# Three expert groups instead of two, with results of the first group finished beside the second's tiles

**Trace summary.** One profiled execution on the slowest core, in us unless ns is written; L12 is line 12 of the kernel. 1 busy time (PEld: TensorE's weight loads), 2 busy tenths in 40 slices (PEclk: granted clock), 3 DMA queues, 4 the chain that ended last, 5 costly groups with the idle time before them and its releaser, 6 DMA issues. The chain is left out here.

```text
span 1794.5 us, 39125 instructions
## 1 busy us (share of the span) xinstructions
PE 1443.7 (80%) x13356; PEld 1028.2 (57%) x13356; DVE 1136.2 (63%) x3165; ACT 866.6 (48%) x2103; POOL 872.6 (49%) x1291
## 2 busy tenths in 40 slices
PE   5886899699959995999599869976996876998532
PEld 3454467556745774577457746763665565776321
DVE  5654777677677767776777677766776533333543
ACT  2441487148615851585267426733771543664210
POOL 5661564355455545553655365526653003444664
PEclk7556799889978996999699969987997897999765
DMA  4940000100000001000100000000000001221221
GB/s 149 409 152 19 24 20 6 32 19 19 17 21 19 19 20 36 1 20 19 36 6 15 19 30 17 4 19 12 2 2 13 17 1 32 59 59 49 65 59 48
DMA packets 59921, 71.16 MB, mean 40 GB/s; under 512 B 9168, under 2 KB 50128, under 8 KB 59600
## 3 DMA queue, kind: packets, MB, share of 16 engines
q1 hardware_dynamic: 51408, 58.18, 9.5%
q0 software_dynamic: 4096, 8.40, 1.5%
q10 hardware_dynamic: 4224, 2.10, 0.4%
HBM read 31.15 MB, written 37.49 MB: 38 GB/s over the span
## 5 line engine op out<-in xcount | busy, mean ns | idle before, releaser
L527 POOL TENSOR_TENSOR pwin<-probT,second_sb 128x256 f32<-128x256 f32 x256 | 163.3, 638 | 462.3 <-issue 391.8
L934 ACT ACTIVATE prob<-psa,negmax 128x384 f32<-128x384 f32 (+3 forms) x512 | 266.9, 526 | 80.4 <-DVE negmax L1125 71.2
L660 PE MATMUL psa<-first_sb,prob 128*128 128x128 f32 x1280 | 262.0, 306 | 44.1 <-ACT probT L954 26.4
L1125 DVE TENSOR_REDUCE negmax<-psa 128x1 f32<-128x384 f32 (+3 forms) x512 | 251.4, 491 | 17.5
L1121 DVE TENSOR_TENSOR psa<-psa,corr 128x144 f32<-128x144 f32 (+1 forms) x512 | 157.4, 308 | 131.0 <-PE psa L647 124.3
L660 PEld LDWEIGHTS psa<-first_sb,prob 128*128 128x128 f32 x1280 | 154.1, 152 | 127.7 <-issue 100.2
L511 POOL TENSOR_TENSOR corr<-cN,second_sb 128x288 f32<-128x288 f32 (+1 forms) x256 | 200.8, 785 | 8.5 <-DVE cN L1289 7.5
L519 POOL TENSOR_TENSOR corr<-corr,second_sb 128x256 f32<-128x256 f32 x256 | 186.6, 730 | 18.8
L954 ACT ACTIVATE probT<-psa 128x128 f32<-128x128 f32 (+3 forms) x256 | 112.1, 438 | 169.3 <-PE psa L660 169.0
L748 PE MATMUL psb<-k,q 128*128 128x128 f32 (+3 forms) x512 | 187.8, 450 | 5.1 <-DVE q L1292 4.8
L770 PE MATMUL psb<-p1T,v 128*128 128x128 f32 x1280 | 187.5, 277 | 0.1
(11 more groups left out here) (211 smaller groups left out, 2548.8 us busy)
## 6 DMA issues: line engine op xcount, KB each, us to landing
sent<-x SPq DMA_DIRECT2D x37, 512.0 KB, 12.5
qk_parts<-p SPq DMA_DIRECT2D x16, 384.0 KB, 2.9
qs<-qk_parts SPq DMA_DIRECT2D x192, 32.0 KB
ks<-qk_parts SPq DMA_DIRECT2D x192, 32.0 KB
ks<-sent SPq DMA_DIRECT2D x78, 64.0 KB, 1.7
sent<-ks SPq DMA_DIRECT2D x78, 64.0 KB, 1.6
we_sb<-in_we SPq DMA_DIRECT2D x1, 4352.0 KB, 17.0
x_sb<-in_x SPq DMA_DIRECT2D x8, 256.0 KB, 2.7
```

What stands on the lines that cost most here:

```text
L527: ins = pool.tensor_tensor(pwin[:, p % HELD, :, 0:P], probT[:, p % HELD, :, t, :], nearT[:, 0:P].unsqueeze(1).broadcast_to([P, 2, P]), ALU ...
L660: ins = pe.transpose(psa[:, TB, P * j:P * j + P], prob[:, u // 2 % 2, u % 2, P * j:P * j + P], ident[:])
L934: act.activation(prob[:, u // 2 % 2, u % 2, 0:n], scores_at(u)[:, 0:n], ACT.Exp, bias=negmax[:, u // 2, u % 2:u % 2 + 1]).then_inc(exp_don ...
L1125: dve.tensor_reduce(negmax[:, u // 2, u % 2:u % 2 + 1], scores_at(u)[:, 0:n], AX.X, ALU.max, negate=True).then_inc(max_ready, 1)
```

**Starting point.**

- time, median of 3: 1801.45 us (1801.37 to 1802.97)
- profiled execution, own time: 1796.49 us
- span of the profiled execution: 1794.5 us
- PE busy: 1443.7 us (80%)
- VectorE (DVE) busy: 1136.2 us (63%)
- GpSimd (POOL) busy: 872.6 us (49%)
- ScalarE (ACT) busy: 866.6 us (48%)
- PE busy in 1520 to 1660 us: 131.31 of 140 us
- PE busy in 1750 to 1794 us: 9.01 of 44 us

**Computes.**

```python
logits = xt @ Wg.T
scores = softmax(logits, axis=-1)
w, idx = top_k(scores, 2)
w = w / (w.sum(axis=-1, keepdims=True) + 1e-20)
cw = zeros((T, E)).at[arange(T)[:, None], idx].add(w)
h = silu(einsum('td,ehd->teh', xt, W1)) * einsum('td,ehd->teh', xt, W3)
out = einsum('teh,edh->ted', h, W2)
y = einsum('te,ted->td', cw, out)
...
x = layernorm(x + y)
```

**Modification.** Batches form three groups, 0-3, 4-6 and 7, of 39, 31 and 15 tiles. The last part now has the tiles of groups 0 and 1, and the steps of batch 7's attention are spread among them by new turn orders. The results of batches 0 to 3 are placed among the tiles of group 1, one batch every 20 steps; those of batches 4 to 7 stay in the tail beside the 15 tiles of group 2. The issue of the gathers is a step of its own, `mfetch`, apart from the sums (`mgather`), and steps of following batches overlap: a batch begins 16 (or 20) places after the one before it, its last step is at place 28. `res_c` moves to another part of the on-chip memory, the padding of `gg` is zeroed once, and the turn orders of the main loop change in places.

```diff
-GROUPS = [list(range(NB - 1)), [NB - 1]]
+GROUPS = [[0, 1, 2, 3], [4, 5, 6], [7]]
...
+SPACING = 20
...
 TENSOR_LAST = """
-    b4 a1 b121 a191"""
+    b4 a4 b2 a2 b2 a13 b1 a3 b1 a3 b1 a3 b6 a3 b3 a1 b3 a2 b3 a3 b2 a3 b1 a2 b1 a1 b1 a2 b1 a1 b1 a1 b1 a2 b1 a5 b1
...
+    a1 b2 a3 b2 a1 b3 a2 b3 a1 b3 a4 b3 a4 b3 a5 b1 a6 b4 a13 b5 a1 b1 a25 b5 a62"""
...
 POOL_TAIL = """
-    a4 b7 a8 b6 a8 b6 a8 b6 a8 b6 a8 b9 a8 b8 a10"""
+    a12 b4 a1 b1 a1 b2 a5 b3 a2 b3 a3 b3 a1 b3 a1 b29 a20"""
...
-        def combine(g):
-
-            steps = []
-            for b in GROUPS[g]:
-                steps += [("mgather", (b, t)) for t in range(TT)] + [("mln1", (b, i)) for i in LN] + [("mout", b)]
-            return [(g, step) for step in steps]
+        def results(bs, spacing):
+
+            at = [0, 3, 6, 9, 11, 14, 17, 20, 22, 24, 26, 28]
+            placed = []
+            for k, b in enumerate(bs):
+                steps = [("mfetch", (b, t)) for t in range(TT)] + [("mgather", (b, t)) for t in range(TT)]
+                steps += [("mln1", (b, i)) for i in LN] + [("mout", b)]
+                placed += [(p + spacing * k, (0, step)) for p, step in zip(at, steps)]
+            return sorted(placed, key=lambda p: p[0])
+
+        def combine(bs):
+
+            return [step for _, step in results(bs, 16)]
+
+        def beside(steps, bs):
+
+            steps = list(steps)
+            for k, (at, step) in enumerate(results(bs, SPACING)):
+                steps.insert(min(at + k + 6, len(steps)), step)
+            return steps
...
-            interleave(tiles(0), [(NB - 1, s) for s in steps_b], step_m, step_b, last)
-            interleave(combine(0) + combine(1), tiles(1), step_m, step_m, tail)
+            ahead, final = list(range(len(GROUPS) - 1)), len(GROUPS) - 1
+            late = tiles(0)
+            for g in ahead[1:]:
+                late += beside(tiles(g), GROUPS[g - 1])
+            interleave([(c, s) for c, s in late], [(NB - 1, s) for s in steps_b], step_m, step_b, last)
+            interleave([(c, s) for c, s in combine(GROUPS[final - 1] + GROUPS[final])], tiles(final), step_m, step_m, tail)
...
-                if kind == "mgather":
+                if kind == "mfetch":
 
                     b, t = i
+                    g = GROUP_OF[b]
                     if b == GROUPS[g][0] and t == 0:
                         for k in range(YT_BUFS):
                             pool.wait_ge(made_out[k], 16 * ((END_TILE[g] + YT_BUFS - 1 - k) // YT_BUFS))
```

More of the change, by code:

```diff
@@ L67 @@
 FOUND = 8
+SPACING = 20
 WE = 2 * HF + P * len(KT)
 TENSOR_ORDER = """
[L73 to L76, removed]
+    a2 b5 a8 b1 a7 b1 a2 b1 a2 b2 a2 b2 a3 b2 a2 b2 a2 b1 a4 b3 a3 b3 a4 b3 a5 b3 a9 b1 a1 b1 a1 b1 a5 b2 a2 b4 a4
+    b3 a5 b4 a1 b1 a1 b2 a1 b1 a1 b1 a2 b3 a3 b3 a1 b2 a1 b1 a2 b3 a2 b2 a2 b1 a2 b6 a1 b1 a1 b2 a1 b3 a4 b3 a1 b3
+    a2 b3 a1 b3 a3 b6 a1 b1 a1 b2 a1 b3 a3 b2 a1 b1 a4 b1 a1 b2 a2 b2 a5 b2 a2 b4 a2 b1 a2 b1 a5 b1 a2 b1 a2 b1 a9
+    b6 a2 b5 a6"""
 TENSOR_LAST = """
-    b4 a1 b121 a191"""
+    b4 a4 b2 a2 b2 a13 b1 a3 b1 a3 b1 a3 b6 a3 b3 a1 b3 a2 b3 a3 b2 a3 b1 a2 b1 a1 b1 a2 b1 a1 b1 a1 b1 a2 b1 a5 b1
+    a1 b1 a3 b1 a3 b1 a1 b1 a8 b1 a3 b3 a2 b2 a1 b1 a3 b3 a2 b1 a1 b2 a2 b1 a1 b3 a1 b1 a1 b1 a3 b1 a1 b2 a1 b1 a1
+    b1 a1 b1 a1 b1 a2 b2 a3 b2 a3 b1 a6 b1 a1 b1 a2 b1 a2 b2 a2 b1 a1 b3 a2 b2 a5 b2 a2 b1 a4 b1 a2 b2 a2 b1 a2 b1
+    a1 b2 a3 b2 a1 b3 a2 b3 a1 b3 a4 b3 a4 b3 a5 b1 a6 b4 a13 b5 a1 b1 a25 b5 a62"""
 TENSOR_TAIL = """
@@ L81 @@
 SCALAR_ORDER = """
-    b3 a2 b2 a12 b2 a5 b1 a12 b9 a2 b3 a4 b1 a1 b1 a4 b2 a5 b2 a3 b1 a1 b1 a4 b1 a1 b1 a4 b4 a5 b2 a4 b4 a3 b2 a1 b2
-    a1 b3 a3 b1 a1 b3 a1 b2 a2 b1 a2 b4 a3 b1 a1 b1 a3 b3 a1 b3 a3 b2 a1 b4 a1 b5 a3 b1 a1 b2 a1 b3 a3 b1 a1 b4 a4
-    b1 a1 b3 a2 b1 a2 b1 a4 b1 a1 b1 a3 b2 a4 b2 a1 b1 a1 b1 a3 b3 a1 b3 a4 b4 a5 b4 a6 b10 a9"""
+    b3 a2 b2 a13 b2 a5 b1 a11 b9 a2 b3 a4 b1 a1 b1 a4 b2 a5 b2 a3 b1 a1 b1 a4 b1 a1 b1 a4 b4 a5 b2 a3 b2 a1 b2 a3 b2
+    a1 b2 a1 b3 a3 b1 a1 b5 a1 b1 a4 b4 a2 b1 a1 b1 a1 b2 a3 b3 a1 b1 a1 b6 a3 b6 a5 b6 a3 b6 a2 b6 a4 b4 a1 b2 a4
@@ L85 @@
+    b3 a4 b1 a1 b2 a4 b4 a5 b4 a19 b10 a9"""
 SCALAR_LAST = """
-    b120 a190"""
+    b2 a25 b12 a3 b2 a1 b2 a2 b6 a3 b2 a1 b1 a2 b1 a1 b1 a3 b3 a3 b1 a2 b1 a1 b1 a3 b1 a5 b2 a4 b1 a3 b2 a9 b1 a3 b5
+    a3 b1 a2 b2 a1 b1 a2 b2 a1 b3 a3 b4 a5 b2 a1 b3 a3 b3 a3 b1 a2 b2 a4 b1 a6 b2 a3 b3 a3 b1 a2 b5 a6 b1 a2 b2 a3
+    b1 a3 b1 a1 b2 a4 b3 a3 b1 a1 b6 a3 b1 a1 b1 a3 b4 a9 b4 a18 b9 a4 b1 a83"""
 SCALAR_TAIL = """
-    b13 a8 b6 a8 b6 a8 b6 a8 b6 a8 b7 a8 b4 a16"""
+    b7 a17 b16 a12 b25 a19"""
@@ L89 @@
 POOL_ORDER = """
-    b1 a2 b3 a145 b119 a6 b10 a7"""
+    a1 b1 a1 b3 a139 b119 a12 b10 a7"""
 POOL_LAST = """
-    a1 b127 a186"""
+    a166 b117 a32 b10 a59"""
 POOL_TAIL = """
-    a4 b7 a8 b6 a8 b6 a8 b6 a8 b6 a8 b9 a8 b8 a10"""
+    a12 b4 a1 b1 a1 b2 a5 b3 a2 b3 a3 b3 a1 b3 a1 b29 a20"""
 VECTOR_ORDER = """
-    b2 a2 b2 a4 b1 a6 b1 a8 b3 a1 b2 a3 b2 a2 b1 a2 b2 a2 b1 a3 b4 a8 b3 a1 b1 a4 b1 a1 b1 a4 b2 a5 b1 a1 b1 a3 b2
-    a2 b2 a2 b2 a4 b2 a3 b3 a2 b3 a1 b2 a1 b1 a2 b1 a1 b5 a4 b2 a1 b1 a1 b2 a2 b2 a3 b2 a3 b3 a1 b6 a2 b1 a1 b2 a2
@@ L98 @@
-    b3 a2 b3 a2 b3 a2 b1 a1 b2 a4 b4 a2 b2 a3 b3 a4 b1 a4 b2 a5 b3 a1 b1 a1 b2 a3 b3 a2 b2 a4 b5 a8 b9 a4 b3 a1 b1
-    a1 b1 a1 b1 a1 b2 a7"""
+    b2 a2 b2 a4 b1 a8 b1 a7 b4 a2 b2 a3 b2 a2 b2 a2 b1 a3 b4 a8 b3 a1 b1 a4 b1 a1 b1 a4 b2 a5 b1 a1 b1 a3 b2 a2 b2
+    a2 b2 a4 b2 a3 b3 a2 b3 a1 b2 a1 b2 a3 b5 a2 b1 a2 b2 a2 b3 a2 b1 a1 b2 a4 b3 a1 b7 a1 b2 a3 b3 a2 b3 a2 b3 a1
+    b1 a1 b2 a2 b3 a1 b7 a4 b2 a2 b4 a2 b2 a5 b3 a4 b2 a5 b5 a13 b6 a1 b2 a5 b1 a4 b3 a1 b1 a2 b2 a1 b2 a7"""
 VECTOR_LAST = """
-    a1 b126 a191"""
+    a1 b4 a3 b2 a1 b2 a14 b1 a3 b1 a3 b2 a2 b2 a1 b4 a2 b3 a1 b3 a2 b1 a1 b2 a2 b2 a4 b1 a2 b2 a3 b3 a4 b1 a5 b2 a4
@@ L102 @@
+    b1 a2 b2 a10 b1 a3 b3 a2 b2 a1 b1 a3 b3 a2 b2 a1 b1 a2 b2 a1 b3 a2 b1 a3 b2 a1 b1 a2 b2 a1 b2 a2 b1 a1 b1 a2 b2
+    a4 b1 a6 b2 a3 b1 a2 b2 a1 b1 a2 b3 a2 b2 a5 b3 a6 b3 a4 b2 a2 b2 a2 b2 a4 b3 a1 b3 a3 b2 a1 b1 a7 b5 a11 b8 a7
+    b1 a6 b2 a2 b1 a4 b1 a11 b1 a1 b3 a68"""
 VECTOR_TAIL = """
-    b1 a1 b3 a1 b1 a2 b2 a2 b5 a1 b1 a4 b2 a3 b4 a5 b2 a3 b4 a5 b2 a3 b4 a5 b2 a3 b4 a5 b2 a1 b1 a2 b5 a5 b2 a1 b1
-    a11"""
+    b1 a5 b3 a1 b1 a9 b2 a1 b2 a4 b3 a3 b1 a2 b8 a2 b1 a1 b2 a4 b3 a5 b21 a10"""
@@ L224, in build @@
         turned_flat = probT[:].rearrange("p a h j i -> p (a h j i)")
-        cT_flat, bandT_flat = q1[:, 0:HALF, :].rearrange("p a n -> p (a n)"), bandT[:].rearrange("p a n -> p (a n)")
+        bandT_flat = bandT[:].rearrange("p a n -> p (a n)")
         corr_flat = corr[:].rearrange("p a h w r -> p (a h w r)")
@@ L231, in build @@
         xt, yt = carve((ks_flat, 0, XT_BUFS * C), (ks_flat, XT_BUFS * C, YT_BUFS * C))
-        found, (res_c,) = vp[:].rearrange("p t h c -> p (t h c)")[:, 0:2 * FOUND * C], carve((cT_flat, 0, TT * C))
+        found, (res_c,) = vp[:].rearrange("p t h c -> p (t h c)")[:, 0:2 * FOUND * C], carve((prob_flat, 4 * HF, TT * C))
         part_c, y = carve((bandT_flat, 0, TT * C), (bandT_flat, TT * C, TT * C))
@@ L481, in store @@
                 sp.dma_start(sent[g][bass.ds(at, P)], yt[:, n % YT_BUFS, :]).then_inc(made_out[n % YT_BUFS], 16)
[L483 to L488, removed]
+            at, final = {}, FIRST_TILE[-1]
+            for lo, hi in ((0, final), (final, NTILE)):
+                for n in range(lo, hi + LEAD):
+                    if n in FIRST_TILE and n < hi:
+                        g = FIRST_TILE.index(n)
+                        sp.wait_ge(sent_in[g], 16 * 2 * TT * len(GROUPS[g]))
+                        sp.wait_ge(where_ready, g + 1)
+                    if n < hi:
                         at[n] = load(g, n)
                     if n - LEAD in at:
-                        store(g, n - LEAD, at.pop(n - LEAD))
+                        m = n - LEAD
+                        store(next(h for h in range(len(GROUPS)) if m < END_TILE[h]), m, at.pop(m))
             sp.wait_ge(y_free, 16 * NB + 16)
@@ L598, in step_m @@
             def step_m(g, kind, i):
-                if kind == "mmeta":
-                    pool.wait_ge(where_ready, g + 1)
+                if kind == "mmeta" and g == 0:
+                    pool.wait_ge(where_ready, 1)
                     for k in range(2):
@@ L903, in step_m @@
                     pe.wait_ge(g_ready, i + 1)
-                    if i == FIRST_TILE[g]:
-                        pe.wait_ge(gg_zero, 2 * g + 2)
+                    if i == 0:
+                        pe.wait_ge(gg_zero, 2)
                     if bank_turn(i) >= 0:
@@ L1385, in step_m @@
             def step_m(g, kind, i):
-                if kind == "mmeta" and i == 0:
+                if kind == "mmeta" and g == 0:
+                    for early in range(len(GROUPS) - 1):
+                        meta(early)
+                if kind == "mmeta" and g == len(GROUPS) - 1:
                     meta(g)
```

**Outcome.** The edit saved 2.5% of the run time.

The changed kernel took 1756.87 us (median of 4 runs, 1752.36 to 1759.71) against 1802.21 us beside it: a ratio of 0.975, 95% interval 0.9738 to 0.9762, so 45 us less.

What follows compares the result with a forecast made beforehand. PE was taken to pace the last part and POOL the tail. Tail 61 us less, last part 11 us longer and main loop nought gave 50 us less: 1752 us, 8 times in 10 between 1725 and 1784.

Steps and rivals of the forecast that it cites:

- The tail: After the last part, POOL-paced: four batches fewer, 15 tiles beside three batches; 80 us instead of about 141, 61 us less.
- Seven more tiles: In the last part, 7 tiles more cost PE 16 us, at 2.3 us of PE each.
- the results beside tiles: In the last part, gathers of batches 0 to 3 cost POOL 39 us; pairs exceeding a tile's slack delay PE, 15 us lost.
- Spreading: In the last part, batch 7 spread among tiles fills PE's idle time, 10.5 us of 70 and 17 of 42; 20 us back.
- The main loop's new orders I take as nought.: In the main loop, the changed turn orders were taken to cost or gain nothing.
- The gathers ahead: In the tail, early gathers hide POOL's 3.8 us wait for the statistics, within a batch's 17.04 us.
- The way to the other side: Every gather pair, sum and normalisation delays the tile chain fully, some 60 us in the last part; about 1815 us; slower 0.05.

**Why the prediction was right, and which step of it failed.**

The forecast was 1752 us within 1725 to 1784; 1756.9 us were measured, 45 us less than before where 50 us were forecast. The stretches are the main loop, the last part (batch 7's attention and all tiles but batch 7's) and the tail (the results that are left, with batch 7's 15 tiles). The forecast was 0, +11 and -61 us for them; the runs show +11, +0 and -56 us. Two misses of 11 us cancelled, one of them in a term without a reason, so that the total came so near is partly luck. The terms, one by one:

- **What carries the gain: the results of batches 0 to 3 left the tail, and spreading batch 7's attention made room for them on PE.** This is the main cause. With these results put back in the tail, and all else as changed, the kernel took 1792.6 us, 35.7 us more; with batch 7's attention again ahead of all tiles it took 1804.2 us, 47 us more, against the 1802.2 us of before. Each helps a little without the other: by the traces the last part and the tail together are 21 and 9 us shorter than before in these two kernels, and 56 us when both are there. The new main-loop orders, which all of them hold, hide some 11 us of each.
- **The tail, forecast 61 us less, 80 where it had been 141.** It is 85.8 us: 61.0 us up to batch 7's first gather (forecast 59) and 24.7 us for batch 7 (forecast 21). The reading of the tail as POOL's was right: eight gathers of 0.94 us with 0.30 us between them, in series, whatever else runs. The last batch grew because the root of batch 6 (1.04 us) and its scaling now stand among batch 7's gathers and sums; in the kernel before with only the gathers moved ahead it grew too, to 24.1 us.
- **Seven more tiles, forecast 16 us, and the results beside tiles, forecast 15 us.** The tiles were not measured by themselves. Without the results PE ended the last part's tiles 248.4 us after the main loop instead of 259.1, so the price of the results is 10.7 us. They hold some 40 us of gathers: only a part of a gather's length delays the tiles. That the part is small holds for the spread order: with the attention ahead of the tiles the same results cost 30.6 us.
- **Spreading, forecast 20 us back.** It was about 26 us without the results: the forecast counted the idle time of two stretches, and PE is now busy 181.7 of the 184 us up to 1600 us at the full granted clock, whereas in sequence it idled 17.6 us of 85 us and then 14.1 us of 40 us at a clock of 0.69. The Trainium skill, "TensorE: Matmul & The Clock Gate", section "What's actually happening", says that a gate passes only a part of the clock's pulses by how busy PE has been of late; by that rule the trace agrees, with 0.69 in the sparse stretch and 1.00 in the dense one. With the results' 10.7 us for 15 this makes the last part no longer than before, where 11 us more were forecast.
- **The failed step: "The main loop's new orders I take as nought."** They cost 11 us here (1745.8 us with the old ones put back) and 13.5 to 19.6 us on the kernel before by themselves (1812.9 us). It is the term that was mis-sized: the work of a batch is the same, but its period went from 174.1 to about 175.6 us, with 1.2 us lost before the statistics of the first normalisation start, where VectorE now waits for PE, and one or two batches in each execution take 2.5 us more; over all traces the main loop ends 12.7 us later in the mean. Which of the four orders does it stays open.
- **The gathers ahead, forecast to hide the 3.8 us wait.** They do, and the root finds its statistics ready; but alone they took only 10.6 us off (medians, 1789.7 against 1800.3 us) and not 3.8 us for each batch: after batches that follow each other in 13.3 us POOL waits for the 15 tiles, 3.90 us and then 6.33 us ahead of batch 7's gathers. In the changed kernel they are worth 10 us.
- **The way to the other side, 1815 us,** in which each gather pair delays the tiles by its whole length, did not come true: from 1555 to 1600 us POOL issues gathers beside batch 7's attention and the tiles, and PE is busy all 45 us. The nearest to it was the sequence with 1804.2 us.

The Trainium skill, "DMA: Bandwidth & Descriptors", section "SWDGE vs HWDGE vs iDMA", says that for DMAs issued from GpSimd a software routine on that engine writes the descriptors. The trace agrees: each gather holds POOL for 0.94 us, while the queue of these DMAs is busy 1.6% of the 16 engines' span. So the results are POOL's work and not bandwidth's, and are hidden beside work of other engines.

**What to carry to other kernels.**

A phase that one helper engine paces, with the main engine idle, is shortened by moving its work beside a stretch in which the main engine is the limit; its price there has to be measured, as it depends on how dense that stretch is (10.7 us beside spread work, 30.6 us beside tiles alone, 45.1 us in the tail). Room has to be made at the same time: regrouping without spreading shortened last part and tail by 9 us, with it by 56 us. When two traces are cut by marks, each mark has to wait for the same things in both: a gather that need not wait for a store moved 5 us from one stretch to the next here. And hand-made or searched turn orders that a change carries along for work that it does not touch are a change by themselves: compare the period of the untouched loop in the two traces before reading anything behind it.

**What the runs showed of the hardware that was not expected.**

A main loop of the same instructions in the same order ended between 1390.4 and 1396.5 us in three executions, and between 1405.1 and 1409.4 us in five with the new orders. A part of such a spread is there before the first batch ends (its first root starts between 163.3 and 167.5 us), and with the new orders single batches need 160.8 us from one normalisation to the next where the others need 158.2 to 159.2. All of the former show a granted clock of 0.74 in their first 40 us, but so do many of the latter, beside others at 0.79; the cause is open. A single pair of traces was thus off by some 6 us in 1400, and the 19 us that the first pair showed for the orders were 11 us between medians.
